# Two graph layers: accumulator tables filled from another queue, and the neighbour weight applied before the gather

**Profiler page.** One profiled execution on the slowest core, in us unless ns is written; L12 is line 12 of the kernel. 1 busy time (PEld: TensorE's weight loads), 2 busy tenths in 40 slices (PEclk: granted clock), 3 DMA queues, 4 the chain that ended last, 5 costly groups with the idle time before them and its releaser, 6 DMA issues.

```text
span 3132.6 us, 33934 instructions
## 1 busy us (share of the span) xinstructions
PE 2359.4 (75%) x8673; PEld 1193.5 (38%) x8673; DVE 1666.7 (53%) x5002; ACT 1166.6 (37%) x2011; POOL 2035.5 (65%) x1575
## 2 busy tenths in 40 slices
PE   0367888888888887777775005888988888888999
PEld 0134444444444444343332002444444444444444
DVE  2034555555555555555553785555555555555566
ACT  0024444444444444444443232222222222222455
POOL 0037778878878888888887204777777777777200
PEclk6688999999999999998898557999999999999999
DMA  9959999999999999999999997777777777777565
GB/s 320 389 105 133 143 147 145 144 146 150 148 144 148 141 139 138 140 142 137 140 137 138 384 374 225 232 232 230 228 228 230 226 225 228 230 230 232 178 203 190
DMA packets 281759, 612.28 MB, mean 195 GB/s; under 512 B 34161, under 2 KB 34290, under 8 KB 281558
## 3 DMA queue, kind: packets, MB, share of 16 engines
q0 software_dynamic: 175616, 411.14, 71.3%
q1 hardware_dynamic: 57558, 105.02, 9.8%
q10 hardware_dynamic: 48384, 93.86, 8.2%
HBM read 326.25 MB, written 296.49 MB: 199 GB/s over the span
## 4 chain that ended last, share of the span: by engine, by line
DMA 44%; POOL 20%; PE 13%; issue 10%; DVE 5%; ACT 1%; SPq 0%; POOLq 0%; DVEq 0%; ACTq 0%
DMA acc<-room 41%; POOL room L445 15%; PE bank L1026 5%; POOL acc L404 5%; PE bank L971 4%; DVE room L790 3%; DMA room<-x_dram,idx_all 2%; PE bank L965 2%; DVE stats L771 1%; PE bank L993 1%; PE bank L1017 1%; SPq L365 0%; DMA room<-acc 0%; ACT room L518 0%; ACT room L567 0%
## 5 line engine op out<-in xcount | busy, mean ns | idle before, releaser
L404 POOL DMA_INDIRECT acc<-room x784 | 1238.8, 1580 | 479.2 <-ACT room L518 235.0
L445 POOL DMA_INDIRECT room<-x_dram,idx_all x784 | 774.8, 988 | 402.7 <-issue 228.8
L917 PE MATMUL bank<-room 128*128 128x512 f32 x1568 | 835.1, 654 | 38.0 <-ACT room L518 37.1
L518 ACT ACTIVATE room<-bank 128x512 f32<-128x512 f32 x784 | 467.2, 596 | 791.1 <-DMA acc<-room 750.9
L971 PE MATMUL bank<-room,sel 128*128 128x512 f32 x1176 | 557.6, 610 | 1.1 <-DMA room<-x_dram,idx_all 0.8
L746 DVE SCALAR_TENSOR_TENSOR room<-agg,in_hi,room 128x512 f32<-128x512 f32 x196 | 147.7, 754 | 740.4 <-ACT room L506 736.2
L909 PE MATMUL bank<-room 128*128 128x128 f32 x1568 | 242.6, 303 | 273.5 <-issue 267.5
L917 PEld LDWEIGHTS bank<-room 128*128 128x128 f32 x1568 | 286.6, 207 | 277.2 <-issue 150.4
L584 ACT CAST high<-room 128x512 fp32r<-128x512 f32 x196 | 121.1, 618 | 689.2 <-DMA room<-x_dram,idx_all 656.9
L909 PEld LDWEIGHTS bank<-room 128*128 128x128 f32 x1568 | 214.2, 209 | 414.3 <-issue 414.1
L723 DVE TENSOR_SCALAR room<-bank,room 128x128 f32<-128x128 f32 x784 | 266.9, 403 | 117.4 <-PE bank L898 117.4
(11 more groups left out here) (101 smaller groups left out, 2441.0 us busy)
## 6 DMA issues: line engine op xcount, KB each, us to landing
room<-acc SPq DMA_DIRECT2D x196, 256.0 KB, 4.9
acc<-agg ACTq DMA_DIRECT2D x3, 12800.0 KB, 69.2
room<-x_dram SPq DMA_DIRECT2D x98, 256.0 KB, 3.0
acc<-in_x ACTq DMA_DIRECT2D x1, 12544.0 KB, 52.3
acc<-room POOLq DMA_INDIRECT x784, 5.8
x_dram<-room ACTq DMA_DIRECT2D x49, 256.0 KB, 5.2
room<-x_dram,idx_all POOLq DMA_INDIRECT x784, 3.8
own_dram<-room ACTq DMA_DIRECT2D x49, 256.0 KB, 3.9
```

Of the source, the lines that this page charges most:

```text
L404: nc.gpsimd.indirect_dma_start(acc_tensors[acc_of(k)], bass.IndirectOffsetOnAxis(to_all[:, k:k + 1].bitcast(U32), axis=0), msg[:, k % MSG, ...
L445: nc.gpsimd.indirect_dma_start(gathered[:, slot, :], None, x1_dram, bass.IndirectOffsetOnAxis(idx_all[:, k:k + 1].bitcast(U32), axis=0),). ...
L518: nc.scalar.activation(msg[:, k % MSG, :], psum_msg[k % GROUP][:], ACT.Copy).then_inc(msg_ready, 1)
L917: nc.tensor.matmul(psum_msg[c][:], mix[:, q, c * P:(c + 1) * P], win[:, q, :], start=True, stop=True).then_inc(msg_summed, 1)
```

**Starting point.**

| stretch, us | what runs | TensorE | VectorE | ScalarE | GpSimd | clock | DMA share | GB/s |
|---|---|---|---|---|---|---|---|---|
| 0 to 75 | preparation, fills | 6.08 | 19.17 | 0.00 | 0.52 | 0.63 | 0.95 | 317 |
| 75 to 150 | fills, support | 22.02 | 2.77 | 5.59 | 0.00 | 0.66 | 1.04 | 387 |
| 800 to 1600 | message stage | 640.58 | 422.43 | 377.79 | 659.81 | 0.93 | 1.03 | 141 |
| 1740 to 1800 | normalisation | 0.00 | 49.44 | 16.88 | 4.81 | 0.50 | 1.05 | 398 |
| 1960 to 2400 | gather stage | 386.95 | 251.36 | 121.57 | 335.82 | 0.97 | 0.77 | 230 |
| 3050 to 3100 | final stage | 50.00 | 33.29 | 29.80 | 0.00 | 1.00 | 0.61 | 206 |

**Computes.**

```python
support = x @ weight
msgs = edge_weight[:, None] * support[col]            # col = dst
out = segment_sum(msgs, row) + bias                   # row = src
x = layernorm(x + out)
...
agg = segment_sum(x[src], dst)
deg = segment_sum(ones, dst)
h_neigh = agg / maximum(deg, 1.0)[:, None]
rst = x @ W_self.T + h_neigh @ W_neigh.T + b
x = layernorm(x + relu(rst))
```

**Patch.** The fills of tables 2 to 4 are issued by SP instead of ScalarE, after the first twelve loads of `xt`. The first six support blocks go to six PSUM banks, so that TensorE need not wait for their evictions. The tables are taken into use one by one, from chunks 6, 20 and 36. In the normalisation stage each block of x1 is transposed and multiplied by the neighbour weight; the product z goes to DRAM, and the gather stage fetches rows of z. The final stage is gone: block b is finished inside the gather stage, two groups after the last group that may add to it under an assumed distribution of destinations, and its self product is made shortly before that and stays in PSUM. Two blocks are left for a tail.

```diff
-FIRST = (8, 24)
+FIRST = (6, 20, 36)
+XIN = 3
+LAG = 2
...
+        def psum_of(s):
+            return banks[s] if s < EARLY else psum_sup
...
         def acc_of(k):
-            if k < FIRST[0]:
-                return 0
-            if k < FIRST[1]:
-                return k % 2
-            return k % ACCS
+            known = 1 + sum(k >= first for first in FIRST)
+            return k % known
...
+        def end_of(b):
+            G = 0
+            while G * G * BLOCKS < (b + 1) * GROUPS * GROUPS:
+                G += 1
+            return G + LAG
+        def ending(G):
+            return [b for b in range(BLOCKS) if end_of(b) == G]
+        TAIL = [b for b in range(BLOCKS) if end_of(b) >= GROUPS]
...
         def _(sp):
...
+            for s in range(XT, 2 * XT):
+                load_xt(s)
+            sp.wait_ge(b0_in, 16)
+            sp.dma_start(acc_tensors[1]..., b0_rows...).then_inc(acc_ready[1], 16)
+            for k in range(2, ACCS):
+                sp.dma_start(acc_tensors[k]..., zeros...).then_inc(acc_ready[k], 16)
+            for s in range(2 * XT, BLOCKS):
+                sp.wait_ge(sup_done, s - XT + 1)
+                sp.dma_start(xt_in_t[:, s % XT, :, :], xt[:, s, :, :]).then_inc(xt_in[s % XT], 16)
...
-            for r in range(ROUNDS):
-                if r >= 1:
-                    sp.wait_ge(own_transposed, r)
-                sp.dma_start(xin[:, 0, :], x1_dram[r * P:(r + 1) * P, :]).then_inc(own_x_in, 16)
-            sp.wait_ge(own_stored, 16 * BLOCKS)
...
+            for b in range(BLOCKS):
+                if b >= XIN:
+                    sp.wait_ge(n1.y_ready, b - XIN + 1)
+                sp.dma_start(xin[:, b % XIN, :], x1_dram[b * P:(b + 1) * P, :]).then_inc(xin_ready[b % XIN], 16)
...
         def _(pool):
...
-            all_stored(pool, n0, ROOM)
+            for q in range(2):
+                pool.wait_ge(z_stored[q], 16 * uses(q, 2, BLOCKS))
...
-                        gathered[:, slot, :], None, x1_dram,
+                        gathered[:, slot, :], None, z_dram,
...
         def _(act):
...
+            def x1_turn(i):
+                act.wait_ge(z_transposed, i + 1)
+                if i >= 2:
+                    act.wait_ge(z_projected, i - 1)
+                nc.scalar.activation(x1_t[:, i % 2, :, :], psum_z_t[i % 2]..., ACT.Copy).then_inc(z_t_ready, 1)
+            def z_store(i):
+                act.wait_ge(z_projected, i + 1)
+                if i >= 2:
+                    act.wait_ge(z_stored[i % 2], 16 * (i // 2))
+                nc.scalar.activation(z_out[:, i % 2, :], psum_y[i % 2][:], ACT.Copy).then_inc(z_ready, 1)
+                act.wait_ge(z_ready, i + 1)
+                act.dma_start(z_dram[i * P:(i + 1) * P, :], z_out[:, i % 2, :]).then_inc(z_stored[i % 2], 16)
...
                 norm(n0, i, i % ROOM, ROOM, y0, xo0, x1_dram)
-            all_stored(act, n0, ROOM)
...
+                if i >= 1:
+                    x1_turn(i - 1)
+                if i >= 2:
+                    z_store(i - 2)
...
+                    for b in ending(G + 2):
+                        if b not in TAIL:
+                            own_turn(b)
+                    for b in ending(G - 2):
+                        root(n1, b, b % 2)
+                    for b in ending(G - 4):
+                        finish(b)
...
+                for b in TAIL:
+                    own_turn(b)
+                    root(n1, b, b % 2)
+                    finish(b)
...
         def _(dve):
...
+            def final(b):
+                q = b % 2
+                dve.wait_ge(xin_ready[b % XIN], 16 * (b // XIN + 1))
+                nc.vector.tensor_scalar(deg[:, b:b + 1], deg[:, b:b + 1], 1.0, None, ALU.max).then_inc(deg1_ready, 1)
+                dve.wait_ge(deg1_ready, b + 1)
+                nc.vector.reciprocal(rdeg[:, b:b + 1], deg[:, b:b + 1]).then_inc(rdeg_ready, 1)
+                dve.wait_ge(rdeg_ready, b + 1)
+                dve.wait_ge(own_projected, b + 1)
+                if b >= 2:
+                    dve.wait_ge(n1.normed, b - 1)
+                nc.vector.scalar_tensor_tensor(y1[:, q, :], agg[:, b, :], rdeg[:, b:b + 1], psum_y[q][:],
+                                               ALU.mult, ALU.add).then_inc(own_added, 1)
+                dve.wait_ge(own_added, b + 1)
+                nc.vector.scalar_tensor_tensor(y1[:, q, :], y1[:, q, :], 0.0, xin[:, b % XIN, :],
+                                               ALU.max, ALU.add).then_inc(n1.y_ready, 1)
+                moments(n1, b, q, y1)
...
                 for G in range(GROUPS):
                     select(G)
                     leave(G)
+                    for b in ending(G - 3):
+                        scales(n1, b, b % 2)
                     if G >= 1:
                         add(G - 1)
+                    for b in ending(G - 1):
+                        dve.wait_ge(added, G)
+                        final(b)
...
         def _(pe):
...
+            def z_transposes(i):
+                pe.wait_ge(n0.normed, i + 1)
+                if i >= 2:
+                    pe.wait_ge(z_t_ready, i - 1)
+                for k in range(KT):
+                    last = nc.tensor.transpose(psum_z_t[i % 2][:, k * P:(k + 1) * P], xo0[:, i % ROOM, k * P:(k + 1) * P], ident[:])
+                last.then_inc(z_transposed, 1)
+            def z_products(i):
+                pe.wait_ge(z_t_ready, i + 1)
+                if i >= 2:
+                    pe.wait_ge(z_ready, i - 1)
+                for k in range(KT):
+                    last = nc.tensor.matmul(psum_y[i % 2][:], x1_t[:, i % 2, k, :], w_a[:, k, :], start=k == 0, stop=k == KT - 1)
+                last.then_inc(z_projected, 1)
+            for i in range(BLOCKS):
+                z_transposes(i)
+                if i >= 1:
+                    z_products(i - 1)
+            z_products(BLOCKS - 1)
...
-                    if g == 0:
-                        own_transposes(r)
-                    if g >= 2:
-                        own_products(r, g - 2)
+                    for b in ending(G):
+                        own_products(b, 1)
+                    for b in ending(G + 1):
+                        if b not in TAIL:
+                            own_products(b, 0)
+                    for b in ending(G + 3):
+                        if b not in TAIL:
+                            own_transposes(b)
...
+                for b in TAIL:
+                    own(b)
```

More of the change, by code:

```diff
@@ L46, in gnn_two_layers @@
     assert rows < 2 ** 13 and ROUNDS == BLOCKS and BLOCKS > 40
-    assert EARLY + GROUPS // EVERY >= BLOCKS
+    assert EARLY + GROUPS // EVERY >= BLOCKS and EARLY <= 6 and len(FIRST) == ACCS - 1
     x1_dram = nc.dram_tensor("x1_dram", [rows, D], F32).ap()
-    own_dram = nc.dram_tensor("own_dram", [rows, D], F32).ap()
+    z_dram = nc.dram_tensor("z_dram", [rows, D], F32).ap()
     sup_dram = nc.dram_tensor("sup_dram", [rows, D], F32).ap()
@@ L105, in gnn_two_layers @@
         any_wide = sb("any_wide", [1, 1], I32)
+        any_late = sb("any_late", [1, 1], I32)
         g_max = sb("g_max", [HALF, 2])
@@ L152, in gnn_two_layers @@
         xo0 = lend(ROOM, D)
-        d0_end = ROOM * (ACCS + 2) * D
+        x1_t = lend(2, KT, P)
+        z_out = lend(2, D)
+        w_s = lend(KT, D)
+        d0_end = (ROOM * (ACCS + 2) + 4) * D
         lend = lender(room[:])
         gathered = lend(RING * GROUP, D)
+        xin = lend(XIN, D)
         x_t = lend(2, KT, P)
[L159 to L162, removed]
         y1 = lend(2, D)
@@ L186, in gnn_two_layers @@
         wide_f = lend(GROUPS, parts=1)
+        blk_f = lend(GROUPS, parts=1)
+        group_i = lend(GROUPS, parts=1).bitcast(I32)
+        due_f = lend(GROUPS, parts=1)
+        due_sq = lend(GROUPS, parts=1)
         col_i = lend(P).bitcast(I32)
@@ L197, in gnn_two_layers @@
         psum_sup = banks[7]
+        def psum_of(s):
+            return banks[s] if s < EARLY else psum_sup
         psum_sum = banks[0:SEL]
         psum_deg = banks[SEL:2 * SEL]
-        psum_t, psum_xt = banks[4:6]
+        psum_z_t = banks[4:6]
+        psum_xt = banks[5]
         psum_y = banks[6:8]
@@ L219, in gnn_two_layers @@
         flag_ready = sem("flag_ready")
+        late_ready = sem("late_ready")
         waited = sem("waited")
@@ L256, in gnn_two_layers @@
         added = sem("added")
-        own_x_in = sem("own_x_in")
+        z_transposed = sem("z_transposed")
+        z_t_ready = sem("z_t_ready")
+        z_projected = sem("z_projected")
+        z_ready = sem("z_ready")
+        z_stored = [sem(f"z_stored{q}") for q in range(2)]
+        xin_ready = [sem(f"xin_ready{q}") for q in range(XIN)]
         own_transposed = sem("own_transposed")
@@ L281, in gnn_two_layers @@
         n1 = Norm(1, 2)
[L282 to L286, removed]
         deg1_ready = sem("deg1_ready")
@@ L295, in general, with late @@
             return eng.value_load(any_wide[0:1, 0:1], min_val=0, max_val=1)
+        def late(eng):
```

(185 more changed lines are left out.)

33 lines of the change are left out of this document (10 added, 23 removed).

**Estimate beforehand.** Each stage was priced by its own limit: DMA for messages and normalisation, GpSimd for gathers, TensorE for the end. 3135 - 182 + 41 + 12 - 35 = 2971 us, range 2925 to 3020.

**After the run.** Change in run time: -5.7%.

The changed kernel takes 2959.74 us (2955.12 to 2962.65, 4 runs) against 3138.22 us for the kernel before in the same sets of runs: a ratio of 0.9431, with a 95% interval of 0.9408 to 0.9454.

What follows compares the result with a forecast made beforehand.

Steps and rivals of the forecast that it cites:

- the end: After the gathers: the final stage is taken out and a tail of two blocks stays, net -182 us.
- the normalisation: Normalisation stage, DMA engines full: storing the projected rows plus a slower hand-over to the gathers costs +41 us.
- the start: Start of the kernel: earlier scatter-adds fill DMA time that lay idle after the fills, -35 us.
- The removed stage: After the gathers: staging, transposing and projecting the sums, about 4.3 us a block, about 207 us taken out.
- the tail of two blocks: After the last gather: two blocks that nothing hides remain, by estimate 25 us.
- the store of z: Normalisation: one more 256 KB store a block, 12.8 MB in all, at 377 GB/s 34 us.
- The slower hand-over: Between normalisation and gathers: a slower hand-over, 7 us, counted within the +41 us.
- even at the lower clock: Normalisation: the projection on the idle TensorE should fit below 4.7 us a block even at the lower clock.
- The gather stage: First to last gather: paced by GpSimd at 988 ns a gather; the work moved in costs +12 us.
- TensorE would pass the pace: Late gather stage: blocks come every second group, so TensorE slightly passes GpSimd's pace, +12 us.
- the idle time: Start: DMA idle for 0.39 and 0.09 of two stretches of 75 us, 36 us to be gained.
- The rival: Gather stage: finishing delays VectorE's additions, sum buffers stall TensorE and GpSimd, 206 us; 3200 us in all; slower 0.03.

Runs made afterwards that it cites:

- run 152: Not a run: words of a sentence on the changed kernel's trace; of gathers starting with more than 0.2 us of VectorE's operation left to run, 152 of 155 are long.

**Why the prediction was right, and which of its steps were not.**

The forecast was 2971 us (2925 to 3020) and the measured time is 2959.74 us. Three of its four terms were mis-sized by about 10 us each: the end by 10 us one way, the normalisation and the start by 13 and 9 us the other way. That the total came within 11 us is partly luck, as these errors offset each other.

**The main cause is the overlap: self products and finishing of a block run while GpSimd gathers.** The measured times give the gain in three steps from 3135.18 us, the kernel before beside these runs. With the new start alone the kernel took 3082.29 us. With the neighbour weight moved into the normalisation as well, but every block's self product and finishing behind the last gather, it took 3136.78 us, as much as the kernel before. With both inside the gather stage it takes 2959.74 us (beside 3138.22 us), 177 us less. The neighbour product is gone from the final stage in both of the last two; in the slower one the self product, which the kernel before made among its gathers, stands in its place (4.8 us of TensorE a block), and the stage after the gathers is even longer, 251.9 us against 211.2. So taking the neighbour product out of the end gains nothing where the self product moves in; how much of the 177 us is owed to the self products and how much to the finishing was not separated. What the move of the weight gives is that a block's sum needs no TensorE work after its last group, only about 3 us of VectorE and one normalisation on ScalarE. In the gather stage the self products and the finishing of 47 blocks cost 36.1 us (1027.1 us with them, 991.0 us with them left out), under 0.8 us a block.

**The end, forecast at -182 us, was -172.2.** The removed stage was priced nearly right, 207 us against 211.2. The term that was mis-sized is the tail of two blocks, by estimate 25 us; it is 39.0 us from the last gather's start. In it the steps of these two blocks follow each other: ScalarE copies a block's transposed rows, TensorE projects them, VectorE and ScalarE normalise, and ScalarE turns to the second block only when the first is normalised. TensorE's clock falls meanwhile (0.68 from 2940 us on). The tail also waits for the block before: ScalarE normalises that one at 2930 us, and with all blocks but the tail's two left out the tail was 28.7 us. The chain of waits of the changed kernel in this tail (L620 copies, L1058 projects, L579 normalises):

```profile
2930.36 0.82 ACT room L579
...
2931.64 0.61 ACT room L620
...
2932.29 0.79 PE bank L1056
2933.08 5.65 PE bank L1058 x8
...
2942.09 0.82 ACT room L579
...
2943.37 0.61 ACT room L620
...
2944.02 0.79 PE bank L1056
2944.81 6.61 PE bank L1058 x8
...
2954.79 0.81 ACT room L579
```

The second block's products start 11.7 us after the first's, and their eight passes take 5.65 and 6.61 us where eight such passes took 3.70 in the loop that finished all blocks after the last gather, with TensorE kept busy.

**The normalisation, forecast at +41 us, was +27.9.** That DMA limits it was right: with half of the projection left out, the stage still moved 405 GB/s and the kernel took 2954.32 us (ratio 0.943 to the kernel before, against 0.9431). The term that was mis-sized is the store of z, 34 us: it was priced as 12.8 MB at the old 377 GB/s, but with z in the stream DMA moved 405 GB/s, so the old traffic ran faster as well. In the traces ScalarE issues the store of x1 every 3.87 us a block instead of 3.48 (medians), and from the first to the last such store the stage grew by 17 us. The slower hand-over, 7 us in the forecast, was too small: from the last store of x1 to the first gather it is 13.5 us instead of 2.9, 10.6 us more. One step does not hold by the rows, and did no harm: the projection was said to fit below 4.7 us a block "even at the lower clock". A block's eight passes take 3.60 us at the granted clock of 1.00 that this stage had; eight such passes took 6.08 us in the first 75 us of the kernel before, a stretch with a clock of 0.63. Had the clock stayed at the 0.50 of the old normalisation, TensorE would by estimate have passed these 4.7 us.

**The gather stage, forecast at +12 us, was +14.7, for another reason than given.** The step that failed is that TensorE would pass the pace towards the end. TensorE is indeed busy 40 of 40 us there, but it never holds GpSimd up: in front of a gather there is a gap of 0.30 us, early and late, and with 47 blocks' self products and finishing left out the gap is the same. What grew is the gather instruction, 1007 ns in the mean instead of 988, which is 15.0 us for 784 of them; the part on the hardware below shows with which VectorE operations the longer ones coincide.

**The start, forecast at -35 us, was -43.8 in the profile.** With the start alone it was -55.6 us in the profile and -53 in the measured times. The mechanism held: scatter-adds begin earlier beside fills that stay, and the gain is DMA time that lay idle, as far as the shares show it: with the start alone they account for 41 of the 55.6 us. They begin at 79 instead of 158 us, 79 us earlier and not some 100. The step that was mis-sized is the idle time: it came from two stretches with shares of 0.61 and 0.91 taken against 1.0, but the first 75 us had 0.95, and full DMA shows as 1.02 to 1.06 in this kernel. Counting work comes nearer: by 300 us 25 to 27 more adds were issued, at 1.93 us each 48 to 52 us.

**The rival, that finishing stalls the sum buffers and gives back 206 us,** did not come about. Self products and finishing together gave back 36.1 us, and not through the buffers: the gap in front of a gather stayed at 0.30 us.

**What to carry to other kernels.**

Work can be moved to an earlier stage where its engine stands idle, but price the moved kernel without the overlap that the move makes room for too: here it was worth nothing with the self products and the finishing behind the gathers. Before moving work onto an engine that is full in its new stage, ask whether it sets the pace there: with TensorE at 100% beside a full DMA, taking half of the projection away gained 5 us. For a stage full of one resource, count the units of work done by a given time (here scatter-adds) rather than adding up busy shares.

**What the runs showed of the hardware.**

**A gather on GpSimd is longer when it starts while VectorE runs an operation with two operands in SBUF.** The timeline of the changed kernel, VectorE and GpSimd only (`y1` and `xin` are operands of L863, the column numbers and `row_f` of L872; L860 has one operand in PSUM, `bank`):

```profile
2706.17 0.95 POOL L480 DMA_INDIRECT room<-z_dram,idx_all  x1 [0.30 <-issue]
2706.30 0.75 DVE L860 SCALAR_TENSOR_TENSOR room<-agg,rdeg,bank 128x512 f32<-128x512 f32 x1
2707.08 0.69 DVE L863 SCALAR_TENSOR_TENSOR room<-room 128x512 f32<-128x512 f32 x1
2707.42 1.17 POOL L480 DMA_INDIRECT room<-z_dram,idx_all  x1 [0.30 <-issue]
...
2708.74 0.66 DVE L872 TENSOR_TENSOR sel<-col_f,row_f 128x512 fp32r<-128x512 f32 x1
2708.89 1.32 POOL L480 DMA_INDIRECT room<-z_dram,idx_all  x1 [0.30 <-issue]
...
2710.05 0.74 DVE L892 SCALAR_TENSOR_TENSOR agg<-bank,in_lo,agg 128x512 f32 x1
2710.52 0.95 POOL L480 DMA_INDIRECT room<-z_dram,idx_all  x1 [0.30 <-issue]
```

The gathers that start while L863 or L872 runs take 1.17 and 1.32 us instead of 0.95; the one that starts beside L892, which reads PSUM, takes 0.95. In both long ones the excess (0.22 and 0.37 us) is the time that VectorE's operation still had to run (0.35 and 0.51 us) less 0.13 to 0.14 us. Counted over the trace, 188 of the 784 gathers start 0.1 to 0.6 us after the start of such an operation (L863, L872, and L879, which subtracts `high` from the gathered rows), and 160 of these are longer than 0.96 us; of the other 596 it is 16. The time that is left tells them apart: of the gathers that start in such an operation with more than 0.2 us of it to run 152 of 155 are long, with at most 0.13 us to run none of 72. Before the change the count by start (L810, L817) is 95 of 116 against 27 of 668, and with self products and finishing left out 69 of 102 against 8 of 682. Only 11 of the long gathers overlap L863. So self products and finishing lengthen gathers less by operations of their own than by moving those that were there already: with them 188 gathers meet one, and without them 102. This is a coincidence counted in traces; no run took the second SBUF operand away. The Trainium skill, in "SBUF — State Buffer", section "Who interferes with whom", says that a VectorE instruction with two inputs in SBUF contends with a GpSimd instruction that reads SBUF, as its second input comes through the read port that both share, and that one with at most one such input, outside its two-port modes, does not. The trace agrees: 160 of 188 against 16 of 596, and a gather reads its indices (`idx_all`) from SBUF.

**DMA took 404 to 405 GB/s in reads and writes together** while the four tables were read and x1 and z stored, more than the 377 GB/s of the same stage without z (398 in a stretch in which two weight loads of 1 MB were landing at its start).

**TensorE's granted clock rose with the moved work.** With no TensorE work in the normalisation the clock was 0.50 (1.2 GHz), and with the projection there, TensorE busy 60 of 60 us from 1760 to 1820 us, it was 1.00 (2.4 GHz).
